# Exponentials queued two steps ahead, later normalisation of output tiles, and split last tiles in an eight-core attention and expert kernel

**Profiler page.** The page is one execution under the profiler, slowest core; times in us unless marked ns, Lnnn a source line. Parts: engine busy times, 40 slices in busy tenths (PEclk is TensorE's granted clock), DMA queues, the critical chain, the costliest instruction groups (busy, mean ns, idle before and its releaser), DMA issues.

```text
span 3436.1 us, 62209 instructions; the slowest of 8 cores (3412.8 to 3436.1 us)
## 1 busy us (share of the span) xinstructions
PE 2642.9 (77%) x14137; PEld 1276.7 (37%) x14400; DVE 1780.9 (52%) x2000; ACT 1777.8 (52%) x3679; POOL 889.2 (26%) x638
## 2 busy tenths in 40 slices
PE   4667577886888878888888788888877777787875
PEld 2334343333344444443444434344443323333332
DVE  4122244565555545655655455555444666666722
ACT  1223222554555556655565566666655445555574
POOL 0333356284212223132122331321321111000001
PEclk8988899999999999999999999999999899998897
DMA  7755433222222223222222232123212121111112
GB/s 139 135 107 123 112 95 111 77 72 39 57 60 55 56 62 90 61 36 54 59 54 64 52 82 58 38 57 65 55 41 56 65 71 65 56 55 53 39 53 82
DMA packets 101691, 237.31 MB, mean 69 GB/s; under 512 B 13668, under 2 KB 63748, under 8 KB 95364
## 3 DMA queue, kind: packets, MB, share of 16 engines
q0 software_dynamic: 18864, 84.42, 15.0%
q1 hardware_dynamic: 82516, 148.90, 13.5%
HBM read 269.44 MB, written 48.38 MB: 92 GB/s over the span
## 4 chain that ended last, share of the span: by engine, by line
PE 58%; DVE 14%; issue 11%; ACT 6%; DMA 4%; POOL 4%; SPq 1%; DVEq 0%; ACTq 0%; another core or an unknown queue 0%; POOLq 0%
PE AUX L467 12%; PE CTX L610 11%; PE S L591 11%; DVE MX L655 9%; PE AUX L544 8%; PE AUX L549 4%; PE AUX L562 3%; ACT P L922 3%; PE AUX L557 3%; PE AUX L568 2%; DVE CXB L714 1%; POOL XN L1049 1%; DMA KP<-ST 1%; DVE XN L785 1%; POOL ACC L1052 1%
## 5 line engine op out<-in xcount | busy, mean ns | idle before, releaser
L655 DVE TENSOR_REDUCE MX<-AUX 128x2 bf16<-128x1024 f32 (+3 forms) x1200 | 1342.1, 1142 | 881.9 <-PE AUX L467 670.7
L922 ACT ACTIVATE P<-S 128x512 bf16<-128x512 f32 (+9 forms) x2560 | 1258.8, 535 | 664.1 <-PE S L591 344.3
L610 PE MATMUL CTX<-P,VP 128*128 128x512 bf16 (+8 forms) x2452 | 870.4, 358 | 330.1 <-ACT P L922 198.3
L467 PE MATMUL AUX<-KP,QP 128*128 128x512 bf16 (+3 forms) x2333 | 707.2, 375 | 299.0 <-DVE MX L655 109.7
L591 PE MATMUL S<-QP,KP 128*128 128x512 bf16 (+3 forms) x2520 | 894.3, 358 | 22.5 <-ACT P L922 9.7
L610 PEld LDWEIGHTS CTX<-P,VP 128*128 128x128 bf16 x2560 | 253.5, 99 | 692.8 <-issue 514.4
L467 PEld LDWEIGHTS AUX<-KP,QP 128*128 128x128 bf16 x2400 | 189.4, 98 | 669.3 <-issue 623.4
L591 PEld LDWEIGHTS S<-QP,KP 128*128 128x128 bf16 x2560 | 252.9, 99 | 284.8 <-issue 67.9
L702 POOL TENSOR_TENSOR ST<-EO,TAB 128x1024 bf16<-128x1024 bf16 x76 | 161.1, 2119 | 607.4 <-ACT EO L882 606.1
L1025 POOL TENSOR_TENSOR XN<-XN,BIASB 128x1024 f32<-128x1024 f32 x34 | 80.0, 2358 | 731.0 <-DMA XN<-x 722.8
L882 ACT ACTIVATE EO<-AUX,BKQ 128x512 bf16<-128x512 f32 (+1 forms) x168 | 104.7, 674 | 254.6 <-PE AUX L544 254.6
(11 more groups left out here) (97 smaller groups left out, 2065.7 us busy)
## 6 DMA issues: line engine op xcount, KB each, us to landing
XT<-xbf_d SPq DMA_DIRECT2D x38, 1024.0 KB, 5.4
FW<-gu POOLq DMA_DIRECT2D x64, 512.0 KB, 5.4
TAB<-tab SPq DMA_DIRECT2D x48, 384.0 KB, 6.0
FW<-dn POOLq DMA_DIRECT2D x32, 512.0 KB, 5.3
XN<-x SPq DMA_DIRECT2D x32, 512.0 KB, 4.5
out<-XN SPq DMA_DIRECT2D x32, 512.0 KB, 2.9
KP<-ST SPq DMA_DIRECT2D x192, 64.0 KB, 2.0
QP<-q_d SPq DMA_DIRECT2D x32, 260.0 KB
```

The source lines that it names most:

```text
L467: i = e.matmul(aux[:, 512 * hh:512 * hh + cols], qp[:, qbuf(s), h, 128 * qt:128 * (qt + 1)], kp[:, n % NSLOT, h, 0:cols], start=True, stop ...
L610: e.matmul(CTX[:, c0:nq], vp[:, n % NSLOT, kt % 4, VO[h]:VO[h] + 128], P[t % 3][:, c0:nq], start=first, stop=last).then_inc(s_pv, 1)
L655: e.tensor_reduce(mx[:, m, 2 * p:2 * p + 2, qt, c], aux[:, :].rearrange("p (b n) -> p b n", b=2)[:, :, 0:cols], axis=AX.X, op=ALU.max).the ...
L922: e.activation(P[t % 3][:, c0:nq], S2[t % 3][:, c0:nq], AF.Exp, scale=0.125).then_inc(s_exp, 1)
```

**Old kernel.**

| what | value |
|---|---|
| median time (3 runs) | 3439.28 us, lowest 3435.64 |
| the profiled execution's own time | 3437.69 us |
| its span, slowest of 8 cores | 3436.1 us (3412.8 to 3436.1) |
| busy: TensorE matmul (PE), weight load (PEld) | 2642.9 us (77%), 1276.7 us (37%) |
| busy: VectorE (DVE), ScalarE (ACT), GpSimd (POOL) | 1780.9 (52%), 1777.8 (52%), 889.2 us (26%) |
| exponentials, L922: count, mean | 2560, 535 ns |
| unloading by ScalarE: EO L882, VP L897, QP L872 | 168, 192, 72 instructions |
| row maxima, L655 on DVE: count, mean | 1200, 1142 ns |
| chain that ended last | PE 58%, DVE 14%, issue 11%, ACT 6% |

**Task.**

```python
def attn(x):                                  # x: (8, 4096, 1024) f32
    Q, K = rope(x @ Wq + bq, x @ Wk + bk)     # 16 heads of 64
    V = x @ Wv + bv
    s = einsum('bhqd,bhkd->bhqk', Q, K)
    p = softmax(where(causal, -inf, s) / 8)
    return einsum('bhqk,bhkd->bhqd', p, V) @ Wo + bo

x = layernorm(x + attn(x))
...                                           # gate_up, swiglu, down, weighted sum of two experts
x = layernorm(x + ffn(x))
```

**Change tried.**

1. ScalarE issues exponentials two steps ahead instead of one.
2. The later steps of an output tile after its residual sum (roots, scale, scaled rows, store) come 4, 6, 8 and 9 slots after the tile instead of 1, 2, 3 and 4; for the tiles of blocks 3 and 35 they keep 1 to 4. The residual sum itself stays in the tile's slot.
3. The residual rows turn over five buffers (three XN and the two halves of ACC) instead of three.
4. The four tiles of the last block are split: units P do seven of eight matmuls of the sum inside block 35 and add them to the residual rows; after the block, O does the eighth straight from CT, which is not stored to memory and read back.
5. In blocks 0 to 2 the last two K units come ahead of their V units; the projections 16 and 17 move from block 3 to block 2, and a fifth S1 chunk of block 4 into block 3.

```diff
-                longs += even([Unit("O", s - 1, qt) for qt in range(4)], 0.2, 1.0)
+                longs += even([Unit("O", s - 1, qt) for qt in range(4)], *((0.2, 1.0) if m < 31 else (0.05, 0.45)))
+            if m == 31:
+                longs += even([Unit("P", s, qt) for qt in range(4)], 0.68, 0.98)
...
                 pr = [x for n in range(4 * s + 4, 4 * s + 8) for x in self.proj(n)]
-                longs += even(pr + [Unit("B")] if s == 1 else pr, 0, 0.72)
-                short += even(self.s1_side(s + 1), 0.8, 0.95)
+                pr = pr[:-6] + [x for x in pr[-6:] if x.kind == "K"] + [x for x in pr[-6:] if x.kind == "V"]
+                if s < 2:
+                    longs += even(pr + [Unit("B")] if s == 1 else pr, 0, 0.72)
+                    short += even(self.s1_side(s + 1), 0.8, 0.95)
+                else:
+                    longs += even(pr, 0, 0.6) + even(self.proj(16) + self.proj(17), 0.62, 1.0)
+                    short += even(self.s1_side(s + 1), 0.72, 0.95)
             else:
-                for n in range(16, 22):
-                    f = (n - 16) / 6
-                    longs += even(self.proj(n), f, f + 1 / 6)
-                    if n > 16:
-                        short += even(self.s1_chunk(4, 7 - (n - 17)), f, f + 1 / 6)
+                for n in range(18, 22):
+                    f = (n - 18) / 4
+                    longs += even(self.proj(n), f, f + 0.25)
+                    short += even(self.s1_chunk(4, 7 - (n - 18)), f, f + 0.25)
+                short += even(self.s1_chunk(4, 3), 0.85, 1.0)
...
+def xi(o):
+    return o % 3 if o < 2 else (o - 2) % 5
...
+    XR = [XN[i][:, :] for i in range(3)] + [ACC[:, 1024 * i:1024 * (i + 1)] for i in range(2)]
...
+                elif x.kind == "O" and x.a == 35:
+                    if k == 7:
+                        i = e.matmul(aux[:, 512 * half:512 * (half + 1)], CT[(4 * 35 + 3) // 2 % 2][:, 128 * x.b:128 * (x.b + 1)],
+                                     WO[:, k, 512 * half:512 * (half + 1)], start=True, stop=True)
+                elif x.kind == "P":
+                    i = e.matmul(aux[:, 512 * half:512 * (half + 1)],
+                                 HB[:, 512 * k + 128 * x.b:512 * k + 128 * (x.b + 1)],
+                                 WO[:, k, 512 * half:512 * (half + 1)], start=(k == 0), stop=(k == 6))
...
+    def lag_o(x):
+        return (1, 2, 3, 4) if x.a in (3, 35) else (4, 6, 8, 9)
...
-            dev_at.setdefault(x.slot + 1, []).append(x)
-            scale_at.setdefault(x.slot + 2, []).append(x)
-            out_at.setdefault(x.slot + 3, []).append(x)
+            dev_at.setdefault(x.slot + lag_o(x)[0], []).append(x)
+            scale_at.setdefault(x.slot + lag_o(x)[1], []).append(x)
+            out_at.setdefault(x.slot + lag_o(x)[2], []).append(x)
...
+    def dve_part(e, x):
+        o = od.find[("O", 35, x.b, 0, 0)].i
         e.wait_ge(s_u, x.u + 1)
         e.wait_ge(s_xb, o + 1)
+        e.tensor_tensor(XR[xi(o)], AUX[x.bank][:, :], XR[xi(o)], ALU.add).then_inc(s_pa, 1)
...
-                while ahead <= od.ahead(k, 1):
+                while ahead <= od.ahead(k, 2):
                     act_exp(e, ahead)
```

More of the change, by code:

```diff
@@ L30 @@
 class Unit:
-    PARTS = {"K": 2, "Q": 2, "Q2": 1, "V": 1, "B": 2, "O": 2, "G": 1, "D": 1, "T": 1, "S1": 1, "M": 1}
+    PARTS = {"K": 2, "Q": 2, "Q2": 1, "V": 1, "B": 2, "O": 2, "P": 2, "G": 1, "D": 1, "T": 1, "S1": 1, "M": 1}
     def __init__(self, kind, a=0, b=0, c=0, d=0):
@@ L182, in build @@
         self.begin[36] = len(self.slots)
-        for _ in range(8):
+        for _ in range(6):
             self.slots.append((None, []))
         for qt in range(4):
-            alone([Unit("O", 35, qt)])
-            for _ in range(3):
-                self.slots.append((None, []))
+            self.slots.append((None, [(Unit("O", 35, qt), 0, 1)]))
+            self.slots.append((None, []))
         for _ in range(6):
@@ L381, in build_program @@
     s_cx = sem("cx_ld")
-    s_xn = [sem(f"xn{i}") for i in range(3)]
-    s_os = [sem(f"os{i}") for i in range(3)]
+    s_xn = [sem(f"xn{i}") for i in range(5)]
+    s_os = [sem(f"os{i}") for i in range(5)]
     s_fw = [sem(f"fw{i}") for i in range(4)]
@@ L394, in build_program @@
     s_zero, s_qz = sem("zero_strips"), sem("zero_rows_q")
+    s_pa = sem("part_added")
     s_oh, s_ln, s_lr = sem("resid"), sem("ln"), sem("ln_scale")
@@ L436, in pe_bank @@
             e.wait_ge(s_oh, y.i + 1)
+        elif y.kind == "P":
+            e.wait_ge(s_pa, y.i + 1)
         elif y.kind == "M":
@@ L503, in pe_waits @@
             e.wait_ge(s_wo, 16)
-        elif x.kind == "O":
+        elif x.kind == "O" and x.a == 35:
+            e.wait_ge(s_norm, 4 * 36)
+        elif x.kind in ("O", "P"):
             e.wait_ge(s_cx, 16 * (x.a - 28 + 2))
@@ L537, in pe_unit @@
             for k in range(8):
-                if (8 * half + k) * parts // 16 != part:
+                if (8 * half + k) * parts // 16 != part or (x.kind == "P" and k == 7):
                     continue
@@ L781, in dve_out @@
         o = x.i
-        xn = XN[o % 3]
+        xn = XR[xi(o)]
         e.wait_ge(s_u, x.u + 1)
-        e.wait_ge(s_xb, o + 1)
-        e.tensor_tensor(xn[:, :], AUX[x.bank][:, :], xn[:, :], ALU.add).then_inc(s_oh, 1)
+        if x.a == 35:
+            e.wait_ge(s_pa, x.b + 1)
+        else:
+            e.wait_ge(s_xb, o + 1)
+        e.tensor_tensor(xn, AUX[x.bank][:, :], xn, ALU.add).then_inc(s_oh, 1)
         e.wait_ge(s_oh, o + 1)
@@ L790, in dve_out @@
         dve_rows(e, xn, STAT[:, 20 * (o % 3):20 * (o % 3) + 20], s_ln, 3 * o)
+    def dve_part(e, x):
+        o = od.find[("O", 35, x.b, 0, 0)].i
+        e.wait_ge(s_u, x.u + 1)
+        e.wait_ge(s_xb, o + 1)
+        e.tensor_tensor(XR[xi(o)], AUX[x.bank][:, :], XR[xi(o)], ALU.add).then_inc(s_pa, 1)
     def dve_scale(e, x):
@@ L838, in vector_program @@
                     dve_out(e, x)
+                elif x.kind == "P":
+                    dve_part(e, x)
                 elif x.kind == "B":
@@ L948, in act_out @@
         else:
-            dst = XN[o % 3][:, :]
-        e.activation(dst, XN[o % 3][:, :], AF.Identity, bias=st[:, 15:16], scale=st[:, 14:15]).then_inc(s_on, 1)
+            dst = XR[xi(o)]
+        e.activation(dst, XR[xi(o)], AF.Identity, bias=st[:, 15:16], scale=st[:, 14:15]).then_inc(s_on, 1)
     def scalar_program(e):
@@ L1005, in build_program, with rows_slot @@
     outs = [x for x in od.units if x.kind == "O"]
+    def rows_slot(x):
+        return od.find[("P", 35, x.b, 0, 0)].slot if x.a == 35 else x.slot
     def xn_slot(x):
-        return x.slot - 12 if x.i < 5 else max(x.slot - 12, outs[x.i - 3].slot + 5)
+        y = rows_slot(x)
+        return y - 12 if x.i < 7 else max(y - 12, outs[x.i - 5].slot + lag_o(outs[x.i - 5])[3] + 1)
     def pool_weights(e, wi):
@@ L1021, in pool_bias @@
         o = x.i
-        e.wait_ge(s_xn[o % 3], 16 * (o // 3 + 1))
+        e.wait_ge(s_xn[xi(o)], 16 * sum(1 for y in range(o + 1) if xi(y) == xi(o)))
         if o == 0:
             e.wait_ge(s_bias, 1)
-        e.tensor_tensor(XN[o % 3][:, :], XN[o % 3][:, :], BIASB[:, :], ALU.add).then_inc(s_xb, 1)
+        e.tensor_tensor(XR[xi(o)], XR[xi(o)], BIASB[:, :], ALU.add).then_inc(s_xb, 1)
     def pool_piece(e, pc):
@@ L1084, in pool_program @@
             if x.kind == "O":
-                todo.setdefault(max(0, x.slot - 6, xn_slot(x)), []).append(("bias", x))
+                todo.setdefault(max(0, rows_slot(x) - 6, xn_slot(x)), []).append(("bias", x))
         side = od.find[("O", 3, 1, 0, 0)].slot
@@ L1215, in sync_program @@
             elif x.kind == "Q" and x.a == 17:
-                at(x.slot + LAG + 3, "q", 5)
+                at(max(x.slot + LAG + 3, od.begin[3] + 1), "q", 5)
         for s in range(6, 36):
@@ L1223, in sync_program @@
         for k, (t, _) in enumerate(od.slots):
-            if t is not None and od.steps[t][4] and od.steps[t][1] % 2 == 1:
+            if t is not None and od.steps[t][4] and od.steps[t][1] % 2 == 1 and t + 1 < len(od.steps):
                 at(k + 5, "ctx", t)
@@ L1230, in sync_program @@
                     at(x.slot0 - 12, "cxs", x)
+                elif x.b == 0 and x.a < 35:
+                    at(od.begin[x.a + 1] + 6, "cx", x)
                 elif x.b == 0:
-                    at(od.begin[x.a + 1] + 6, "cx", x)
+                    at(od.begin[35] + 64 + 12, "cx", x)
                 if x.a >= 4:
-                    at(x.slot + 4, "st", x)
+                    at(x.slot + lag_o(x)[3], "st", x)
         side = od.find[("O", 3, 1, 0, 0)].slot
@@ L1255, in sync_program @@
                     o = x.i
-                    if o >= 5:
-                        e.wait_ge(s_os[o % 3], 16 * ((o - 2) // 3))
+                    if o >= 7:
+                        e.wait_ge(s_os[xi(o)], 16 * ((o - 2) // 5))
+                    elif o >= 5:
+                        e.wait_ge(s_of, 32)
                     elif o >= 2:
```

(16 more changed lines are left out.)

**Effect.** The edit saved 3.4% of the run time.

The changed kernel takes 0.9646 of the time before (95% interval 0.9608 to 0.9685), 3320 us against a median of 3442 us in the same series; a first series gave 0.9663 (0.9584 to 0.9742). It is faster by 3.5%.

The account below looks back on a forecast made before the run. TensorE was taken as neither full nor starved, but stopped by other engines' blocked in-order queues. Gains of 60 + 60 + 20 + 20 less 30 make 130 us: 3310 us, eight times in ten between 3245 and 3375 us.

Parts of the forecast that it names:

- a common 30 us: Whole kernel: work moved ahead and new bank waits give back perhaps 30 us of the four predicted gains.
- Half of the 127 us of waiting outside the last stretch, 60 us; 30 us given back: Outside the last 876 us: exponentials queued two steps ahead remove half of TensorE's 127.3 us wait for them, 60 us.
- 126.7 us of waiting in the last 876 us; half, 60 us: Last 876 us: later output-tile normalisation removes about half of TensorE's waits for exponentials and context copies, 60 us.
- Keys ahead of values: 20 us: Projections: ordering keys before values takes some 20 us from TensorE's 36.1 us wait for rotated keys.
- The split last tiles: 20 us less at the end: Kernel's end, 43.8 us: seven eighths of the projection done earlier leaves four pipelined tiles plus scaling and storing, 20 us less.
- The feared way to the other side: Some 250 accumulator unloadings, each behind one more exponential, delay TensorE 135 us: about 3515 us; slower by over 2%, chance 0.04.

**Why the prediction came out right, and which of its terms did not.**

The forecast of 3310 us (3245 to 3375) stands against 3320 us, 0.9646 of the time before. Its four gains were put at 60, 60, 20 and 20 us, less a common 30 us. They came out at 39, about 48, 23 and 3 us, some 113 of the 122 us gained; no run ties the other 9 us to a part. The waits that the sum named are the right ones. That the total came so close is partly luck: the gains were taken 47 us too large, the last of them almost wholly, and the common deduction covered most of that.

**The main cause.** TensorE stopped less for ScalarE's exponentials, by two parts of the change, in two places. In blocks 4 to 27 (attention with projections and experts beside it) it was the exponentials issued two steps ahead: with the kernel before changed in this alone, these blocks fall from 2049.7 to 2009.2 us (mean of eight cores), and with it alone taken out of the changed kernel they are at 2048.0 us again. In blocks 28 to 34 (attention with output tiles beside it) it was the later normalisation of output tiles: with the old, early normalisation alone put back they take 608.5 us, with the late one 579.7, before 620.2 us. On core 3 the wait for exponentials fell there from 43.6 us before to 17.7 us with two steps and early normalisation, and to 1.3 us with both parts. About 40 us each from before to after, of a mean span 127 us shorter; the second step helps with 11 us in the second place too, as long as normalisation is early.

**"Half of the 127 us of waiting outside the last stretch, 60 us; 30 us given back."** The mechanism is as described, and the hand-back was forecast where it came: taking the second step out of the changed kernel costs 39 us, all in blocks 4 to 27. There 71 us less waiting for exponentials met about 35 us more for row maxima, accumulator banks and context copies. One long stop of 14 to 22 us only changes its name: it is a wait of VectorE and ScalarE for GpSimd's part of the first expert's gate, which the second step did not shorten. In blocks 0 to 3 the second step gives next to nothing, 2.5 us for 30 us less waiting: there TensorE then waits for loads of the transposed input and for stored keys.

The cause named, an exponential that stands behind ScalarE's unloading of another bank, is about half of it. Of the 104.1 us that TensorE waited for exponentials in blocks 4 to 27 of core 3 before, 54.5 us fell on exponentials that ScalarE issued right behind such an unloading and 39.7 us on those behind a step of an expert's gate, the long stop of 18 us among them. Moving the exponentials ahead in the queue, nothing else, took this waiting from 97.9 to 26.5 us (mean of eight cores). The Trainium skill says, in "PSUM — Partial Sum Buffer", section "Engine vs sequencer instructions", that ScalarE's and VectorE's queues are strict first in, first out; the trace agrees.

**"126.7 us of waiting in the last 876 us; half, 60 us."** It gave 40.5 us in blocks 28 to 34, and some 7.5 us in block 35 (110.8 us before, 103.3 us in the changed kernel with the last block's tiles left whole). The cause named, normalisation instructions of ScalarE and VectorE that wait for each other, holds: ScalarE waited 111.7 us for the statistics in blocks 28 to 34 before, and 1.2 us after, and from block 28 on 54.2 of the 68.4 us of late exponentials on core 3 fell on those right behind the roots of a normalisation. The two parts of the change overlap here: with early normalisation the second exponential is worth 11 us (620.2 to 609.3), with late normalisation nothing (576.4 with one step, 579.7 with two). The part that was context copies did not go: from block 28 on, 45.2 us before and 51.4 us after on core 3. In blocks 28 to 34 the second step raised it (44.4 to 54.3 us in the kernel before) and the late normalisation took that rise back (54.6 to 44.7 us). The late steps were not run without the five row buffers.

About half of the gain in this stretch is no wait at all. As a mean of eight cores TensorE's idle time in it falls from 140.2 to 121.3 us and its busy time from 480.0 to 458.4 us, at the same matmuls. With early normalisation put back alone, the idle time is 140.3 and the busy time 468.2 us. So the late normalisation took 19 us of idle and 10 us of busy time, and the second step no idle but 12 us of busy time.

The matmuls ran faster: one score matmul of 512 columns took 416 ns before and 387 ns after on core 3 (mean over the stretch). The clock's records hold two levels, 1.2 and 2.4 GHz; the stretch spent 108.4 us at the lower one before, 78.2 us with early normalisation and 58.5 us after (mean of eight cores). Each of TensorE's eight longest stops before, 3.9 to 4.7 us on core 3, ends within 3 us of a fall to the lower level. The Trainium skill's "TensorE: Matmul & The Clock Gate", section "HAM oscillation — how this bites in real kernels", tells of waits between bursts of matmuls that bring the lower clock back; these records agree. No term of the sum had priced it. How much of the fall in busy time is the clock's, and how much is matmul records that overlap more, was not separated.

**"Keys ahead of values: 20 us."** Right in size, by a mechanism that was named only in part: with the old order of projections put back alone, the kernel took 23 us more and blocks 0 to 3 were 25 us longer. Less waiting for rotated keys (43.6 us in the old order, 18.7 us in the new, core 3) was nearly cancelled by more for input loads (24.2 to 43.0 us). A 13.1 us wait for queries went, most likely because the same part of the change moves two projections a block earlier; the two were not run apart.

**"The split last tiles: 20 us less at the end."** This term failed. Behind block 35 the end did come 18 to 20 us sooner (45.5 to 25.1 us), as forecast. But the projection's matmuls moved into block 35 were priced inside a common deduction, as if TensorE had room there: the block takes 118.8 us with split tiles, and 103.3 us with whole ones and those of block 34 spread over it as before, so 15.5 of 18.1 us come back, and in that form the kernel took 0.9628 of the time before, not to be told from 0.9646. Nor did the row load behind the store, 8.9 us with that store on core 3's chain before, have to be bought by splitting: with whole tiles and five row buffers the chain behind block 35 holds no row load, and yet that stretch is 43.2 us: the store and reload of the context stay, and the four tiles' normalisations follow each other.

**The feared way to the other side**, 135 us of delayed unloading, did not come. TensorE's wait for projections' banks grew by 9.8 us in blocks 4 to 27 of core 3. Of 84 unloadings of rotated projections, ScalarE still reached 83 before TensorE had finished the unit (84 before), so the exponential ahead of them cost those no time.

**What to carry to other kernels.**

If the buffers allow it, queue the work that the busiest engine waits for one step further ahead in another engine's in-order queue, and put instructions that wait for a third engine some slots behind their cause. Price it by stage, and credit no more than about half of a wait that goes: here 71 us less waiting gave 39 us in one stage, and 30 us less gave 2.5 us in another. Follow the longest stops back past the engine that the profile names, since a third engine may be their cause. Work taken from the tail into a loop that the same engine bounds gave back nearly all that the tail saved: compare the two stretches together.

**What the runs showed of the hardware that was not expected.**

In blocks 4 to 27 of core 3, TensorE's busy time fell by 17.7 us (1684.8 to 1667.1) with the same matmuls, while the granted clock did not rise (0.98, 0.97). The large lines' own times did not fall (context matmuls 627.9 us before and 630.6 us after, scores 627.6 and 629.6 us), and the durations of all matmul records together rose from 3031 to 3046 us; busy time, the union of the records, shrank because neighbouring ones overlap more. A stop thus costs more than its idle time in the records, here 17.7 us beside the 20.4 us by which the idle time fell (364.3 to 343.9). The Trainium skill's "Perfetto Trace Analysis", section "Tensor Engine Instruction (MATMUL, LD_WEIGHTS)", says that a matmul's recorded end is an estimate, so the split of the 38 us into busy and idle is that of the records; the stretch's length is measured.
